# A tower of token norm, attention and graph-routed experts: the end in two halves, the window read earlier, the first rows earlier

## The chip, the cores and the metric

One Trainium2 chip, one core of it. The metric is the device time of one execution in microseconds (us); 716.91 us is the median of three runs of the kernel before.

## The reference, cut to what matters

4096 tokens (32 tiles of 128) with D = 64 features go through three stages.

```python
x = concat(h_q[idx], clip(outcomes), clip(log1p(abs(times))))   # 66 features and a bias
h = layernorm(x @ W_proj.T + b) * g + b                          # token part
h = h + linear_attention(layernorm(h))                           # 8 heads of 32, causal in 128 tokens
xf = layernorm(h)
# graph attention: 262144 edges (src, dst) over 16384 nodes drawn, clipped to the 4096 rows that exist
e  = leaky_relu(a_src[src] + a_dst[dst]);  ee = exp(e - segment_max(e))
agg = segment_sum(h_gat[src] * ee / segment_sum(ee)) + b_gat     # 4 heads x 4 experts
scores = layernorm(agg).mean(heads);  w = softmax(top2(scores))
out = h + sum_e w_e * (gelu(xf @ W1[e] + b1[e]) @ W2[e] + b2[e]) # 4 experts
```

## The kernel before, in words

One program for five engines that meet by semaphores; the order on each engine is written out by hand. TensorE does products and transposes, VectorE the norms, sorts and scans, ScalarE the evacuations of PSUM and all exp, gelu, sqrt, GpSimd the indirect gathers and scatters (one DMA of 128 rows each), SyncE all other DMAs.

**Start** (0 to 45 us). SyncE issues indices, features (`outcomes`, `times`), constants, parameters, the nine weights (L357), the two edge arrays of 1 MB (L358, L359), two fills, and only then the two feature rows `cat_t` (L369), which wait for VectorE's `feats_done`. TensorE begins with `vo` (eight products of weights, L711) when all weights are there, then the first group's transposes (L719) and its token product (L733), which needs the feature rows. ScalarE's `clamp_term` (L592) stands between the first group's attention inputs and the second group's evacuations.

**Middle** (45 to 372 us). Eight groups of 512 tokens: token norm, keys and queries, attention, second norm, node table (`tab`, `a_dst`). Into VectorE's gaps go the edge keys, their sorting in rows (`fill`), and from the fifth group on the merge of one chunk of kept keys (`chunk`). `node_part(7)`, the last, comes after the second norm of the last group. SyncE then stores the last nodes' rows (L385, L386), and after them the sorted keys (L404), waits, reads a window of 128 x 132 keys back (L411), and VectorE reads it (L1416 to L1421).

**Window** (372 to 656 us). GpSimd gathers 132 columns of source rows (L518), between them 32 scatters (L514). TensorE does nine steps of expert work (`experts()`: a group of 512 nodes is four steps: two for the gelu layer, two for the output layer), counts the window's keys as products of one-hot codes (L845), and six turns of clamped keys, each followed by one step. VectorE then takes the 132 columns in four groups q of 40, 40, 38, 14: scores, running maximum, exponentials by ScalarE (L659, L660), running sums, store (L431). Ahead of the exponentials of q = 1 and q = 2 ScalarE takes four expert steps each (`EXPERTS_SCANNING`). After q = 3 follow the carry between partitions, `clamped_part` (L1387 to L1335), the fades, and on TensorE and ScalarE the last nine expert steps. GpSimd pulls 32 tiles of segment ends (L532).

**End** (656 to 711 us). All on VectorE, for 32 tiles at once: the merge of `carried`, `add_b2` (L1406), masks and merge of `pulled`, the gate (L1554 to L1594, with Sqrt and Exp from ScalarE), and the result in three pieces (L1601, L1603), of which ScalarE scales nine tiles (L686).

`further(engine, which, body)` is a loop for later turns that is not entered with these inputs; the engine reads its bound and jumps over the body.

Of the kernel before, what the change touches and what calls it, by code (L numbers as in the profile page):

```python
# [26 lines left out]
P = 128  # L27
N_TOK, D, N_Q = 4096, 64, 25000
NT = N_TOK // P
# [16 lines left out]
AD_COLUMN = 66  # L46
# [21 lines left out]
N_VAR = 3 * NG + 1  # L68
# [5 lines left out]
EXPERTS_FIRST, EXPERTS_COUNTING, EXPERTS_SCANNING = 9, 1, 4  # L74
# [12 lines left out]
FIRST_PULLED = 24  # L87
# [7 lines left out]
RESULT_VEC, RESULT_ACT = ((0, 12), (12, 23)), (23, 32)  # L95
# [3 lines left out]
VEC_TURN = 71  # L99
# [38 lines left out]
def build(nc, A, out):  # L138
    with ExitStack() as ctx:
# [73 lines left out]
        pulled = cut([NT, SROW])  # L213
        gate = cut([16, NT])
# [51 lines left out]
        nonempty = sb("nonempty", [P, NT])  # L266
# [59 lines left out]
        order = ["vo", ("turn", 0), ("token", 0)]  # L326
# [21 lines left out]
        def _(sp):  # L348
            sp.dma_start(q_idx[:], A["idx"]).then_inc(S("idx_in"), 16)
            sp.dma_start(feats[:, 0, :], A["outcomes"]).then_inc(S("feats_in"), 16)  # L350
            sp.dma_start(feats[:, 1, :], A["times"]).then_inc(S("feats_in"), 16)
            sp.dma_start(const[:], A["const"]).then_inc(S("const_in"), 16)
            sp.dma_start(par[:], A["par"].to_broadcast([P, B_WIDTH])).then_inc(S("par_in"), 16)
            for dst, name in ((w_tok, "w_tok"), (half_of(w_kq, 0), "w_kq"), (half_of(w_kq, 1), "w_kq"),
                              (w_vt[:, :, 0:D], "w_vt"), (w_vt[:, :, D:], "w_vt"), (w_o, "w_o"),
                              (w_hid[:], "w_hid"), (w_outp[:], "w_outp"), (w_gat[:], "w_gat")):
                sp.dma_start(dst, A[name]).then_inc(S("weights_in"), 16)  # L357
# [9 lines left out]
            sp.wait_ge(S("feats_done"), 2)  # L367
            for r in range(2):
                sp.dma_start(cat_t[D + r:D + r + 1, :], feats[:, r, :]).then_inc(S("cat_rows"), 16)  # L369


            sp.wait_ge(S("const_in"), 16)
            sp.wait_ge(S("cat_rows"), 32)
# [22 lines left out]
            store_nodes(range(3, NG))  # L396
# [10 lines left out]
            def window(i, later):  # L407
# [38 lines left out]
            for n, (a, b) in enumerate(RESULT_VEC + (RESULT_ACT,)):  # L446
                sp.wait_ge(S("result"), n + 1)
                sp.dma_start(view[:, a:b], h2[:, a:b, :]).then_inc(S("stored"), 16)
            sp.wait_ge(S("stored"), 16 * (len(RESULT_VEC) + 1))
# [3 lines left out]
        def _(pool):  # L453
# [42 lines left out]
            pool.wait_ge(S("adrow_written"), 16 * NG)  # L496
            pool.wait_ge(S("zero_written"), 16)

            def window(i):
                def wait(name, value):  # L500
# [5 lines left out]
                pool.indirect_dma_start(out=ad_first[:], out_offset=None, in_=d_adrow,  # L506
                                        in_offset=bass.IndirectOffsetOnAxis(i_first[:, 0:1], 0))\
                    .then_inc(S("ad_first_in"), 16)
                for f in range(SW):
                    if f == AD_COLUMN:  # L510

# [12 lines left out]
                for t in range(NT):  # L524
                    if t == NT // 4:
# [6 lines left out]
                    pool.indirect_dma_start(out=pulled[:, t, :], out_offset=None, in_=d_seg,  # L532
                                            in_offset=bass.IndirectOffsetOnAxis(i_end[:, t:t + 1], 0))\
                        .then_inc(S(f"pulled_in{t // FIRST_PULLED}"), 16)
                wait("turn_done", every(i, 1, 1))

            window(0)
            further(pool, 2, window)
# [3 lines left out]
        def _(act):  # L542
# [51 lines left out]
            evacuate("vo", (w_vo, ACT.Copy, whole))  # L594
            token_part(0)
            key_terms()
            for g in range(NG):
# [9 lines left out]
                if g == 0:  # L607
                    clamp_term()
# [5 lines left out]
                for b in range(TG * g, TG * g + TG):  # L614
# [8 lines left out]
                    if b % 2 == 0:  # L623
                        for c in (b, b + 1):
                            evacuate(("values", c), (vals[:, c % 4, :, 0:D], ACT.Copy, lambda v: v.rearrange("p (h e) -> p h e", h=H)))
                    if g and b == TG * g + 1:
# [23 lines left out]

# [1013 lines left out]
```

## Time and profile before

| | |
|---|---|
| median of three runs | 716.91 us (715.95 to 722.56) |
| the profiled execution | 713.16 us, of which the span 711.3 us |
| busy: TensorE, VectorE, ScalarE, GpSimd | 475.4, 509.1, 172.2, 273.7 us |
| mean granted TensorE clock | 0.607 of 2.4 GHz |

Each part of the argument is read from one stage: the profile page gives the shares of the chain that ended last, the timeline the order, the table by stretches what is busy in a stage. "L" and a number is a line of the kernel before. A name such as `arena` is a buffer in which many tiles lie.

### The profile page before, as it was taken

The page shows a single profiled execution, that of the slowest core. Times are in us where ns is not written, and L with a number is a line of the kernel's source. Part 1 is how long each engine was busy: PE and PEld are TensorE (multiplying, and loading weights), DVE is VectorE, ACT ScalarE, POOL GpSimd, SP SyncE. Part 2 cuts the span into 40 slices and gives each one's busy share as a digit, 9 for nine tenths or more (in the row PEclk, how much of TensorE's full clock was granted, in tenths as well). Part 3 has the DMA queues.
Part 4 walks back from the last instruction along what each step waited for, and adds up shares of the span by engine and source line. Part 5 has one row for each costly group of instructions (what it writes and reads, how often), then busy time and mean ns, then how long its engine had stood idle before and what let it go on. Part 6 is the DMA issues. An engine that isn't in the chain of part 4 may idle for free.

```text
span 711.3 us, 7600 instructions
## 1 busy us (share of the span) xinstructions
PE 475.4 (67%) x2343; PEld 337.6 (47%) x2343; DVE 509.1 (72%) x1948; ACT 172.2 (24%) x300; POOL 273.7 (38%) x260
## 2 busy tenths in 40 slices
PE   2363765768698786866859998199999783477000
PEld 2242545446475565653735665177766552344000
DVE  3559999999886778888846921998770465730888
ACT  1461330413333151524212200000000242032023
POOL 4324032240301210010003777777787776475000
PEclk9976675755757585768755555555555555555555
DMA  7000002000000000000002110000000112020002
GB/s 236 20 7 7 1 0 71 1 7 4 5 7 1 11 1 3 1 3 1 4 1 41 9 9 8 9 4 3 3 6 8 25 36 62 15 32 9 0 2 59
DMA packets 28931, 13.09 MB, mean 18 GB/s; under 512 B 22906, under 2 KB 26825, under 8 KB 28498
## 3 DMA queue, kind: packets, MB, share of 16 engines
q1 hardware_dynamic: 21522, 9.64, 5.2%
q0 software_dynamic: 7360, 2.89, 3.7%
q8 instruction: 20, 0.33, 0.2%
q14 instruction: 29, 0.24, 0.1%
HBM read 8.15 MB, written 5.02 MB: 19 GB/s over the span
## 4 chain that ended last, share of the span: by engine, by line
DVE 44%; POOL 26%; PE 12%; issue 10%; ACT 3%; DMA 2%; SPq 2%; POOLq 0%; DVEq 0%; ACTq 0%
POOL arena L518 19%; POOL d_ad L514 5%; PE ps L756 4%; DVE h L1142 4%; POOL stat L471 3%; DVE nv L1140 3%; DVE ck L1195 2%; DVE key_a L1000 2%; DVE key_a L1001 2%; PE ps L870 2%; DVE key_b L1000 2%; DVE ck L1196 2%; DVE key_b L1001 2%; PE ps L859 2%; DVE cen L1098 1%
## 5 line engine op out<-in xcount | busy, mean ns | idle before, releaser
L518 POOL DMA_INDIRECT arena<-d_tab,si x132 | 134.7, 1020 | 40.2 <-issue 40.2
L471 POOL TENSOR_TENSOR stat<-stat,half 128x4 f32<-128x4 f32 x24 | 32.1, 1338 | 282.0 <-DVE stat L1101 282.0
L756 PE MATMUL ps<-y_exp,arena 128*128 128x65 f32 x512 | 90.3, 350 | 60.9 <-DVE nv L1140 60.9
L845 PE MATMUL ps<-arena 128*128 128x128 bf16 x450 | 113.5, 432 | 18.3 <-DVE arena L1303 18.3
L756 PEld LDWEIGHTS ps<-y_exp,arena 128*128 128x128 f32 x512 | 88.1, 267 | 71.7 <-issue 68.9
L845 PEld LDWEIGHTS ps<-arena 128*128 128x128 bf16 x450 | 78.4, 175 | 55.3 <-DVE arena L1303 18.5
L554 ACT ACTIVATE arena<-ps 128x512 f32<-128x512 f32 (+2 forms) x65 | 36.8, 571 | 146.7 <-PE ps L859 93.8
L859 PE MATMUL ps<-arena,w_hid 65*128 65x512 f32 x64 | 58.5, 1079 | 9.0 <-ACT arena L554 9.0
L870 PEld LDWEIGHTS ps<-w_outp,arena 128*128 128x128 f32 x256 | 55.6, 331 | 13.8 <-ACT arena L554 13.6
L870 PE MATMUL ps<-w_outp,arena 128*128 128x64 f32 x256 | 56.7, 420 | 4.1 <-ACT arena L554 4.1
L619 ACT ACTIVATE arena<-ps 128x1024 f32<-128x1024 f32 x32 | 32.8, 1024 | 93.0 <-PE ps L822 93.0
L1303 DVE TENSOR_SCALAR arena<-lb 128x128 bf16<-128x128 bf16 (+1 forms) x448 | 50.4, 217 | 6.7 <-PE ps L845 6.4
L1303 DVE TENSOR_SCALAR arena<-tb 128x128 bf16<-128x128 bf16 (+1 forms) x448 | 51.4, 222 | 0.0
L460 POOL DMA_INDIRECT arena<-in_h_q,q_idx x32 | 37.1, 1159 | 11.3 <-issue 8.7
L532 POOL DMA_INDIRECT arena<-d_seg,i_end x32 | 30.6, 957 | 19.9 <-DMA d_seg<-arena 10.4
L645 ACT ACTIVATE y_exp<-ps 128x512 f32<-128x512 f32 x16 | 9.6, 599 | 112.7 <-PE ps L870 112.7
L514 POOL DMA_INDIRECT d_ad<-a_dst,i_start x32 | 33.0, 1032 | 9.8 <-issue 9.8
L859 PEld LDWEIGHTS ps<-arena,w_hid 65*128 65x128 f32 x64 | 19.4, 326 | 33.9 <-ACT arena L554 18.8
L1142 DVE TENSOR_REDUCE h<-nv 128x64 f32<-128x512 f32 x32 | 32.9, 1028 | 1.1
L819 PE MATMUL ps<-y_exp 128*128 128x256 bf16 x128 | 27.0, 351 | 8.8 <-DVE arena L1131 8.5
L822 PE MATMUL ps<-arena 32*128 32x128 f32 x512 | 31.1, 372 | 0.0
L796 PE MATMUL ps<-arena 64*128 64x512 f32 x64 | 29.4, 1068 | 0.7 <-ACT arena L554 0.7
(284 smaller groups left out, 699.3 us busy)
## 6 DMA issues: line engine op xcount, KB each, us to landing
arena<-d_tab,si POOLq DMA_INDIRECT x132, 2.4
arena<-in_src SPq DMA_DIRECT2D x1, 1024.0 KB, 7.6
arena<-in_dst SPq DMA_DIRECT2D x1, 1024.0 KB, 10.1
d_blocks<-key_a SPq DMA_DIRECT2D x1, 1024.0 KB, 4.5
d_seg<-arena SPq DMA_DIRECT2D x2, 480.0 KB, 2.6
arena<-in_h_q,q_idx POOLq DMA_INDIRECT x32, 2.8
d_ad<-a_dst,i_start POOLq DMA_INDIRECT x32, 2.1
arena<-d_seg,i_end POOLq DMA_INDIRECT x32, 2.4
```

The lines of the kernel that those rows point to most:

```text
L460: pool.indirect_dma_start(out=emb[:, t, :], out_offset=None, in_=A["h_q"], in_offset=bass.IndirectOffsetOnAxis(q_idx[:, t:t + 1], 0))\
L471: pool.tensor_tensor(stat[:, 2, :], stat[:, 1, :], half[:, 0:TG], ALU.pow).then_inc(S("rstd_ready"), 1)
L514: pool.indirect_dma_start(out=d_ad, in_=a_dst[:, t, :], in_offset=None, out_offset=bass.IndirectOffsetOnAxis(i_start[:, t:t + 1], 0), boun ...
L518: pool.indirect_dma_start(out=rows[:, f, :], out_offset=None, in_=d_tab, in_offset=bass.IndirectOffsetOnAxis(si[:, f:f + 1], 0))\
L554: last = act.activation(out_, view(ps[:, (done - 1) % 2, :]), func)
L619: act.activation(att[:, b % 2], ps[:, 4:8, 0:2 * P].rearrange("p j (m s) -> p j m s", m=2), ACT.Relu).then_inc(S("att_ready"), 1)
L756: last = pe.matmul(ps[:, 2 + m, j * (D + 1):(j + 1) * (D + 1)], att[:, b % 2, j, m, :], vals[:, b % 4, h, :], start=True, stop=True)
L845: ins = pe.matmul(ps[:, bank_, 0:P], lo[:, f::n], hi[:, f::n], start=first and f == 0, stop=last and f == n - 1)
L859: pe.matmul(bank(("hidden", g, x)), w_hid[:, x * HID:(x + 1) * HID], x2_t[:, g * GW:(g + 1) * GW], start=True, stop=True).then_inc(S("bank ...
L870: last = pe.matmul(ps[:, 4 + n % 2, k * 256 + x * D:k * 256 + (x + 1) * D], hid[:, x, (2 * q + k) * P:(2 * q + k + 1) * P], w_outp[:, x * ...
L1142: then(dve.tensor_reduce(h2[:, b, :], nv[:].rearrange("p m j e -> p e (m j)"), X, ALU.add))
L1303: last = TS(rows_[:, j * columns:(j + 1) * columns], bits[:, 0:columns], float(j), None, ALU.is_equal)
```

## The change

Four edits.

1. **Start.** Parameters come second. `w_tok`, a row of ones (a DMA, in place of VectorE's memset of `cat_t`), and the three weights of `vo` come ahead of the feature rows; then the feature rows; then the other weights and the edge arrays. TensorE waits for each weight apart, and does `vo` behind the first transposes. ScalarE does one tiny Exp ahead of the first token evacuation. `clamp_term` comes after the first pair of value evacuations.
2. **Keys.** SyncE stores the sorted keys and reads the window back before it stores the last nodes' rows. VectorE reads the window ahead of `node_part(7)`. GpSimd's gather of `ad_first` comes at column 4.
3. **Expert work and clamped part.** Four expert steps also ahead of q = 3 and two ahead of the chain; `clamped_part` in two pieces ahead of q = 2 and q = 3 (a generator), half of `add_b2` ahead of q = 3 and half before the merge of `carried`.
4. **End.** Merge of `pulled`, gate and result for tiles 0 to 15, then for 16 to 31; in each half ScalarE scales six tiles.

```diff
-EXPERTS_FIRST, EXPERTS_COUNTING, EXPERTS_SCANNING = 9, 1, 4
+EXPERTS_FIRST, EXPERTS_COUNTING, EXPERTS_SCANNING = 9, 1, (0, 4, 4, 4)
+EXPERTS_CHAINED = 2
-RESULT_VEC, RESULT_ACT = ((0, 12), (12, 23)), (23, 32)
+PARTS = ((0, 16), (16, 32))
+ACT_GATED = (6, 6)
+B2_FIRST = 16
 # SyncE
             sp.dma_start(q_idx[:], A["idx"]).then_inc(S("idx_in"), 16)
+            sp.dma_start(par[:], ...)                      # then times, outcomes, const
+            sp.dma_start(w_tok, A["w_tok"]).then_inc(S("w_tok_in"), 16)
+            sp.dma_start(cat_t[FEATS - 1:FEATS, :], A["const"][0:NT, C_ONE:C_ONE + P]).then_inc(S("cat_rows"), 16)
+            ...                                            # w_vt twice, w_o
+            sp.wait_ge(S("feats_done"), 2)
+            for r in range(2):
+                sp.dma_start(cat_t[D + r:D + r + 1, :], feats[:, r, :]).then_inc(S("cat_rows"), 16)
+            ...                                            # w_kq, w_hid, w_outp, w_gat, then src, dst
-            store_nodes(range(3, NG))
+            store_nodes(range(3, NG - 1))
...
                 sp.dma_start(wk[:], d_keys[...])
                 if not later:
+                    store_nodes((NG - 1,))
                     sp.wait_ge(S("tab_written"), 16 * NG)
 # ScalarE
                 evacuate(("turn", g), ...)
+                if g == 0:
+                    evacuate("vo", (w_vo, ACT.Copy, whole))
+                    act.wait_ge(S("biases_set"), 1)
+                    act.activation(fade[:, 0, 0, 0:1], biases[:, 0:1], ACT.Exp)
                 evacuate(("token", g), ...)
...
                 for q in range(GROUPS):
-                    if first and 0 < q < GROUPS - 1:
-                        for _ in range(EXPERTS_SCANNING):
+                    if first:
+                        for _ in range(EXPERTS_SCANNING[q]):
                             next(expert_work, None)
+                    if first and q == GROUPS - 2:
+                        fade_of("fade_shift", 1).then_inc(S("faded"), 1)
...
+                if first:
+                    for _ in range(EXPERTS_CHAINED):
+                        next(expert_work, None)
                 act.wait_ge(S("chain_shift"), every(i, 1, 1))
 # TensorE, after the clamped counts
-                for _ in range((GROUPS - 2) * EXPERTS_SCANNING):
+                for _ in range(sum(EXPERTS_SCANNING) + EXPERTS_CHAINED):
                     next(expert_work)
 # VectorE
-            then(dve.memset(cat_t[D:FEATS, :], 1.0))
...
             second_norm(NG - 1)
+            further(dve, 1, later_chunk)
+            read_window(0)
             node_part(NG - 1)
-            further(dve, 1, later_chunk)
...
+                    if not later and q == GROUPS - 2:
+                        clamped_work = clamped_part()
+                        next(clamped_work)              # up to the shift of its fade
+                    if not later and q == GROUPS - 1:
+                        next(clamped_work, None)        # the faded sums
+                        add_b2(slice(0, B2_FIRST))
...
                 if not later:
-                    clamped_part()
+                    add_b2(slice(B2_FIRST, NT))
                 dve.wait_ge(S("carry_in"), every(i, 16, 16))
                 merge(carried, ...)
-                ...                                     # add_b2, masks and merge of pulled
...
+            for n, (a, b) in enumerate(PARTS):
+                t, size = slice(a, b), b - a
+                dve.wait_ge(S(f"pulled_in{n}"), 16 * size)
+                masked(pulled[:, t], nonempty[:, t], t)
+                merge(pulled, "part_faded", n + 1, t, "part_shift", True)
+                ...                                     # the gate and the result, as before, of tiles t
```

## Rows read from the trace of the kernel before

**Rows 1.** The page: shares of the span of the chain that ended last, by engine.

```profile
DVE 44%; POOL 26%; PE 12%; issue 10%; ACT 3%; DMA 2%; SPq 2%; POOLq 0%; DVEq 0%; ACTq 0%
```

**Rows 2.** Busy by stretch: us; us and count of PE, PEld, DVE, ACT, POOL; clock; DMA.

```profile
11.80:16.60 4.80, 4.63 (x20) 4.02 (x20) 0.00 (x0) 0.65 (x2) 1.15 (x2) 1.00 0.99 377
45.00:120.00 75.00, 45.40 (x312) 32.04 (x310) 72.29 (x111) 19.49 (x31) 22.43 (x13) 0.66 0.06 18
```

**Rows 3.** Timeline of the start: start, us, engine, line, idle before and its releaser.

```profile
7.33 0.94 POOL L460 DMA_INDIRECT arena<-in_h_q,q_idx  x1 [0.30 <-issue]
7.81 0.50 DVE L954 TENSOR_SCALAR lows<-lows,par 32x128 f32<-32x128 f32 x1
10.66 1.71 SPq L369 DMA_DIRECT2D arena<-lows  x2
20.00 1.97 PE L733 MATMUL ps<-arena 67*128 67x64 f32 x8 [3.49 <-DMA arena<-lows]
31.17 2.29 DVE L981 TENSOR_TENSOR key_a<-arena 128x2048 f32<-128x2048 int32 x1
35.82 1.28 ACT L606 ACT_TABLE_LOAD   x1
40.47 2.05 ACT L592 ACTIVATE arena<-key_a,biases 128x2048 f32<-128x2048 f32 x1
```

**Rows 4.** DMA issues: KB each and median us from issue to landing.

```profile
arena<-in_dst SPq DMA_DIRECT2D x1, 1024.0 KB, 10.1
arena<-in_h_q,q_idx POOLq DMA_INDIRECT x32, 2.8
par<-in_par SPq DMA_DIRECT2D x1, 233.0 KB, 3.8
```

**Rows 5.** Waits from 371 to 560 us: who for whom, us, times, longest.

```profile
DVE clamped L1309 <- PE ps L845: 25.1, 1, 25.1
```

**Rows 6.** Timeline of the window: TensorE's steps, the keys' read, counts, last q.

```profile
371.01 7.19 PE L859 MATMUL ps<-arena,w_hid 65*128 65x512 f32 x8
380.18 0.23 DVE L1416 CAST ki<-wk 128x132 int32<-128x132 f32 x1 [7.80 <-DMA wk<-d_keys]
404.00 31.76 PE L845 MATMUL ps<-arena 128*128 128x128 bf16 x130
594.53 1.28 ACT L659 ACT_TABLE_LOAD   x1
602.42 0.26 DVE L1464 TENSOR_TENSOR arena<-arena 128x56 f32<-128x56 f32 x1 [0.80 <-DMA arena<-d_tab,si]
605.41 3.14 DVE L1487 TENSOR_TENSOR_SCAN arena<-arena 128x14 f32<-128x14 f32 x20
```

**Rows 7.** Timeline of the last expert work, the last pull, and VectorE behind them.

```profile
616.91 3.52 PE L870 MATMUL ps<-w_outp,arena 128*128 128x64 f32 x16
652.09 0.94 POOL L532 DMA_INDIRECT arena<-d_seg,i_end  x1 [0.30 <-issue]
656.43 0.23 DVE L1332 COPY acc_m<-new_m 128x128 f32<-128x128 f32 x1 [26.91 <-ACT fade L672]
677.63 0.28 DVE L1554 TENSOR_SCALAR new_m<-acc_s 128x128 f32<-128x128 f32 x1 [2.91 <-issue]
```

**Rows 8.** Stretches as in rows 2: clamped part, add_b2, merge, gate, result.

```profile
617.60:628.20 10.60, 6.82 (x19) 4.21 (x19) 9.11 (x22) 3.27 (x5) 8.35 (x8) 0.50 0.37 46
659.25:668.00 8.75, 0.00 (x0) 0.00 (x0) 8.69 (x2) 0.00 (x0) 0.00 (x0) 0.50 0.00 0
668.00:674.75 6.75, 0.00 (x0) 0.00 (x0) 5.77 (x16) 1.70 (x2) 0.00 (x0) 0.50 0.00 0
677.60:691.32 13.72, 0.00 (x0) 0.00 (x0) 12.70 (x36) 1.82 (x3) 0.00 (x0) 0.50 0.00 1
691.32:708.50 17.18, 0.00 (x0) 0.00 (x0) 16.71 (x14) 8.71 (x36) 0.00 (x0) 0.50 0.19 44
```

**Rows 9.** A gather of GpSimd beside VectorE's key arithmetic in the start.

```profile
32.46 2.37 POOL L460 DMA_INDIRECT arena<-in_h_q,q_idx  x1 [0.30 <-issue]
```

More of the change, by code:

```diff
@@ L665, in window @@
                 if first:
-                    act.wait_ge(S("fade_shift"), 1)
-                    act.activation(fade[:], fade[:], ACT.Exp).then_inc(S("faded"), 1)
                     for _ in expert_work:
                         pass
-                for n in range(2):
-                    act.wait_ge(S("fade_shift"), every(i, 2, 2 + n))
-                    act.activation(fade[:], fade[:], ACT.Exp).then_inc(S("act_scan"), 1)
+                    fade_of("fade_shift", 2).then_inc(S("act_scan"), 1)
+                else:
+                    for n in range(2):
+                        fade_of("fade_shift", every(i, 2, 1 + n)).then_inc(S("act_scan"), 1)
             for _ in range(EXPERTS_FIRST + HIST_TURNS * EXPERTS_COUNTING):
@@ L1400, in clamped_part @@
                 masked(clamped, hist[:], slice(0, NT))
-                merge(clamped, "faded", 1)
+                shift(clamped)
+                mine, own = own, before
+                yield
+                dve.wait_ge(S("faded"), 1)
+                before, own = own, mine
+                add_faded(clamped)
                 own = before
             def add_b2(tiles):
-                dve.wait_ge(S("y_read"), tiles.stop // 2)
+                dve.wait_ge(S("y_read"), (tiles.stop + 1) // 2)
                 then(TT(y_exp[:, tiles], y_exp[:, tiles], across(B_B2, NE_EXP * D, tiles.stop - tiles.start), ALU.add))
@@ L1531, in window @@
                 if not later:
-                    clamped_part()
+                    add_b2(slice(B2_FIRST, NT))
                 dve.wait_ge(S("carry_in"), every(i, 16, 16))
-                merge(carried, "act_scan", every(i, ACT_TURN, GROUPS + 2))
-                if not later:
-                    add_b2(slice(0, NT))
-                for n, tiles in enumerate((slice(0, FIRST_PULLED), slice(FIRST_PULLED, NT))):
-                    size = tiles.stop - tiles.start
-                    dve.wait_ge(S(f"pulled_in{n}"), every(i, 16 * size, 16 * size))
-                    masked(pulled[:, tiles], nonempty[:, tiles], tiles)
-                merge(pulled, "act_scan", every(i, ACT_TURN, GROUPS + 3))
+                merge(carried, "act_scan", every(i, ACT_TURN, GROUPS + 1 if later else GROUPS + 2))
+                if later:
+                    for n, (a, b) in enumerate(PARTS):
+                        dve.wait_ge(S(f"pulled_in{n}"), every(i, 16 * (b - a), 16 * (b - a)))
+                    masked(pulled_late, nonempty_late[:], slice(0, NT))
+                    merge(pulled_late, "act_scan", every(i, ACT_TURN, GROUPS + 2))
                 dve.memset(c_(2)[:, 0:1], 0.0).then_inc(S("turn_done"), 1)
                 dve.wait_ge(S("turn_done"), every(i, 1, 1))
-                assert own.n == VEC_TURN + (not later), own.n
+                assert own.n == (VEC_TURN if later else VEC_FIRST), own.n
             turns = number(dve, 2)
@@ L1578, in _ @@
-            soft = gate[:, 8:12, :]
-            TT(soft, score, gate[:, 1, :].unsqueeze(1).to_broadcast([P, NE_EXP, NT]), ALU.subtract).then_inc(S("soft_shift"), 1)
-            ahead = agg2.rearrange("p t c -> p (t c)").rearrange("p (x t) -> p x t", t=NT)
-            pairs = [(o, ahead[:, NE_EXP * (o - 1):NE_EXP * o - o, :]) for o in range(1, NE_EXP)]
-            for o, higher in pairs:
-                ins = TT(higher, score[:, o:, :], score[:, :NE_EXP - o, :], ALU.is_gt)
-            then(ins)
```

263 lines of the change are left out of this document (151 added, 112 removed).

## The prediction

> **What bounds the kernel now.** First the chain that ended last: 44% of the span on VectorE, 26% on GpSimd [rows 1]. That is an average; the bound changes by stage. *Start*: the first token product begins at 20.00 us, held by the feature rows' transfer, whose issues began at 10.66, behind the edge arrays, one of which took 10.1 us to land [rows 3, 4]. *Middle*: between 45 and 120 us VectorE is busy 72.29 of 75 us [rows 2], so what reaches its first long instructions earlier moves everything behind it. *Window*: GpSimd stands on the chain, but that is one of two routes that end nearly together. VectorE's last group of columns waits just 0.80 us for the last gather [rows 6]; ahead of it VectorE had stood 25.1 us for TensorE's counts of keys [rows 5], and TensorE's chain starts with the expert steps at 371.01 and is still in them until 404.00, without looking at the window [rows 6]. *Tail*: at 652.09 the last pull is issued, but VectorE goes on only at 656.43, having stood 26.91 us for the fade's exponential, which ScalarE's program puts behind the last expert step [rows 7]. From there VectorE works alone to 708.5.
>
> **Start, term by term.** *Feature rows.* Now SyncE's first 18 issues fill 0.7 to 10.66 [rows 3], 0.55 each. The parameters, issued second at 1.25 and 3.8 us in landing [rows 4], are there at 5.1; VectorE's arithmetic from L954 [rows 3] to the last clip took 1.3 us, so `feats_done` comes near 6.4, when SyncE has done the ten issues ahead of that wait (6.2). The two row issues take 1.71 us [rows 3] and end at 8.1. Landing without bulk ahead is not shown for them: between the 2.8 us of a gather beside the same loads [rows 4] and the 8.4 us from their last issue to 20.00, behind the edge arrays. I take 2.8, the row without the edge arrays: 10.9. TensorE is busy anyhow: the fourth gather, issued at 7.33, is there at 10.1; transposes and `vo`, 4.63 us of work together [rows 2], end at 14.8, which hides a landing of up to 6.7 us. Token product: 14.8 instead of 20.00 [rows 3]; the Exp's load (1.28 us) behind `vo`'s evacuation ends just after the product and costs 0.2: **-5.0**. *The load* at 35.82 then no longer stands among the attention inputs [rows 3]: **-1.3**. *`clamp_term`* (2.05 us at 40.47 [rows 3]) leaves the way to the second token product, which waited for the evacuation behind it; 0.2 is overlap: **-1.8**. It moves in front of attention's second tile, which VectorE, hardly idle from here on [rows 2], reaches only behind the second group's norm and the key arithmetic; it costs nothing (2 us if that cover were gone). *Edge arrays*: five issues behind the rows, the second array is issued near 11.5 and lands, by its 10.1 us [rows 4], at 21.6; two activations of 2.05 us later, at 25.7, the first key operation may start; VectorE, 5.0 earlier than 31.17 [rows 3], reaches it at 26.2. That is a cover of 0.5 us; if landing is 2 us later, 1.5 us of gain is gone. The memset removed and the DMA of ones added lie beside all this.
>
> Sum of the start **-8.1**; ends -2 (rows land as slowly as now and edge arrays hold the keys) and -10. I carry it whole through the middle, where every transfer starts from a semaphore of the same chain and shifts with it.
>
> **Keys ahead of the nodes' table.** The window's read, at 380.18 now [rows 6], can follow the second norm; gathers, which also wait for the node table, begin some 8 us earlier. What gets faster triggers nothing: TensorE's steps begin at the same place, and the one-hot codes that it wants at 404.00 were ready before. The last gather now costs 0.80 us [rows 6], and other work is put there. **0**; ends -0.8 and +1 (a jump over a loop body, 2.91 us at its dearest [rows 7], now stands ahead of the read, and both ahead of `node_part(7)`; together about 4 us, as long as VectorE waited there for the nodes' evacuation).
>
> **Expert work.** Nine of 32 steps were left for the tail; now three. In the time of the kernel before: up to q = 1 nothing changes. Ahead of q = 2 VectorE gets the clamped part, 10.2 us of 10.6 [rows 8], less its sums (2.9, by the formula below): 7.3. But there it stood 6.7 us for ScalarE's steps, which end in the load at 594.53 [rows 6]; q = 2 ends at 602.7 instead of 601.6 (602.42 less its wait). Ahead of q = 3 come the sums, 2.9, and 8.7/2 = 4.4 of `add_b2` [rows 8]; the scores, as before 2.0, end at 612.0. ScalarE meanwhile does four steps from 597.5: the first is ready, two take TensorE 7.2 and one 3.5 us [rows 6, 7], evacuations between them 1.9, the load 1.28: 611.4. So q = 3, from 602.42 to 608.55 in the trace [rows 6], ends at 616.1, **7.6 later**, and pulls with it: the last is issued at 659.7 [rows 7], there at 662.5. TensorE's two chained steps end as `ends` is ready. Now the gain: it takes up the remaining steps at 616.9 + 7.6 = 624.5 [rows 7]; 3.6 and twice 3.5 of products, 1.9 of evacuations: the last ends at **637** instead of 654.7 (656.43 less a load and the exponential).
>
> **End.** From 637 VectorE: half of `add_b2` 4.4, merge of `carried` 4.3, the jump 2.9 [rows 7], to 648.6. For a half: an instruction of n columns takes about 0.16 us + 1.04 ns x n here (640 columns 0.82, 32 columns 0.18), and 0.03 between. Gate, 13.7 us [rows 8]: 31 instructions one after another at 0.19 fixed are 5.9, the rest halves: 9.8. Masks and merge, 6.7 [rows 8], without the copy: 3.8. Result: ten tiles' product 2.8, their sums 3.4, the sums of ScalarE's six tiles 2.4: 8.6; ScalarE's 24 activations at 8.71/36 = 0.24 [rows 8] take 5.8 and are hidden. A half: 22.2. The first has its pulls by 642.5 and runs from 648.6 to 670.8; the second has them at 662.5 and ends at 693.0. With the last store as before, 2.8: 695.8 against 711.3, **-15.5**; ends -8 (a held tail, below) and -19 (two halves without their doubled fixed cost of some 4 us). Halving itself only loses; the expert steps pay.
>
> ScalarE's switches between Exp and Gelu rise, three pairs for one in this stretch. In the trace one costs the 1.28 us of its load [rows 3, 6], and the next activation follows within 0.02 us. The Trainium skill (ScalarE: Activation LUTs, What ACT_TABLE_LOAD costs) puts a drain of about 1.38 us beside every load; by that, four loads more on the way to the last step and one fewer at the start give an estimate of +4 and a time of about 697. The trace's spacing decides against it.
>
> **Sum**: -8.1 + 0 - 15.5 = -23.6 against the profiled 713.16 us. That execution lies 3.75 below the median 716.91; from the median, 693.
>
> **Rivals.** *The start's gain is lost* in the middle, where TensorE's granted clock is a mean 0.66 [rows 2] and may fall into another pattern; -2 + 0 - 15.5: about 699. *The tail is held*: ScalarE's third batch and the two chained steps stand ahead of exponentials that VectorE needs; if each batch takes some 4 us more than the products allow, the last step ends near 645: -8.1 - 8, about 701. For it speak the 6.7 us that VectorE stood at q = 2 for such a batch. *Gathers do bound the window*: then some 7 us more come off, 686; against it stand the 25.1 us for the counts.
> *Slower: pulls locked out.* VectorE now works through from 637 to 671 beside the pulls, which before ran against an idle VectorE. A gather beside key arithmetic took 2.37 us instead of 0.94 [rows 9]. If pulls could be issued only in VectorE's gaps, the first half's last five would come behind `add_b2` and merge (11 us late) and the second's 16 at 1.25 us behind the first half: its 22 us would start 31 us late, 726 before the start's gain, 718 with it, and 722 from the median. It decides beyond 8.3 us of slack (662.5 to 670.8), and takes the whole gain at 32. Against it: pulls beside 0.83 us instructions in the clamped part kept their pace of 1.25 us but for 0.3. The Trainium skill (SBUF - State Buffer, Who interferes with whom) has VectorE and GpSimd share a port pair by an exclusive lock for a whole instruction, but exempts `tensor_tensor` from stalling descriptor generation; nearly all of this work is of that kind.
>
> **Chances.** Forecast as told (687 to 698) 0.58; start lost 0.15; tail held 0.14; gathers' gain 0.04; pulls locked out 0.04; several losses that end within 1% 0.05. Range: 684 to 706, which leaves out the lock, the joint losses, and little else. What this kernel's runs can tell from no change is about 1%: faster by more (under 709.7) 0.90, within 0.06, slower 0.04.
>
> **What would show it.** Right: first token product near 15, second group's norm near 37, last expert evacuation 17 us earlier against the window's start than now, VectorE's 26.91 us wait gone, TensorE's counts in the window as long as now, last gather earlier with no effect. Wrong: token product still waiting for `lows`; q = 3's exponential later than 8 us behind; VectorE waiting for pulls between the halves; a half above 24 us.

## The result and the profile after

The median is **687.12 us** (four runs, 685.45 to 687.74), against 718.64 us for the kernel before, timed alongside: a ratio of 0.9554, with an interval of 0.9501 to 0.9606. (Ratios here leave out runs more than 1.5% above the fastest run of their kernel; the spread itself is a subject below.) The profiled execution took 685.45 us with a span of 683.5, that is 27.8 off the span of before, where the sum had 23.6.

The chain that ended last, on the page of the kernel after, answers to [rows 1]:

```profile
DVE 50%; PE 38%; ACT 4%; POOL 3%; issue 3%; DMA 1%; DVEq 0%; ACTq 0%; SPq 0%; POOLq 0%
```

GpSimd had 26% of the chain and has 3%; TensorE had 12% and has 38%. So the gathers, one of the window's two routes, have left the chain, and the route over TensorE's counts is alone on it. Rows from the timeline of the kernel after that answer to [rows 3, 6, 7] (start, us, engine, line; in brackets the idle time before and its releaser):

```profile
15.10 1.97 PE L767 MATMUL ps<-arena 67*128 67x64 f32 x8
26.37 2.28 DVE L1018 TENSOR_TENSOR key_a<-arena 128x2048 f32<-128x2048 int32 x1
37.41 0.42 DVE L1133 TENSOR_REDUCE stat<-arena 128x4 f32<-128x256 f32 x1 [2.18 <-ACT arena L571]
...
360.27 0.23 DVE L1330 CAST ki<-wk 128x132 int32<-128x132 f32 x1 [3.02 <-issue]
360.86 7.19 PE L900 MATMUL ps<-arena,w_hid 65*128 65x512 f32 x8
365.46 1.06 POOL L530 DMA_INDIRECT arena<-d_tab,si  x1 [8.66 <-DMA d_tab<-tab]
393.85 31.77 PE L886 MATMUL ps<-arena 128*128 128x128 bf16 x130
...
601.61 3.14 DVE L1558 TENSOR_TENSOR_SCAN arena<-arena 128x14 f32<-128x14 f32 x20
625.22 4.43 DVE L1472 TENSOR_TENSOR y_exp<-y_exp,par 128x4096 f32<-128x4096 f32 x1 [11.31 <-ACT y_exp L666]
626.37 4.10 POOL L545 DMA_INDIRECT arena<-d_seg,i_end  x1 [0.30 <-issue]
636.76 0.23 DVE L1369 TENSOR_TENSOR arena<-arena,nonempty 128x64 f32<-128x64 f32 x1 [2.85 <-issue]
651.44 2.73 POOL L545 DMA_INDIRECT arena<-d_seg,i_end  x1 [0.31 <-issue]
658.95 0.22 DVE L1369 TENSOR_TENSOR arena<-arena,nonempty 128x64 f32<-128x64 f32 x1
```

The token product starts at 15.10 for 20.00, the first key operation at 26.37 for 31.17, the norm of the second group (L1133) at 37.41 for 45.43. TensorE's first expert step is at 360.86 for 371.01, VectorE's read of the window at 360.27 for 380.18, the first gather at 365.46 for 383.51: the gathers gained 8 us on TensorE. The last scans start at 601.61; before it was 605.41, without the four expert steps that now stand ahead of them. So the gathers' head start on VectorE's last group of columns grew by some 14 us. From 625.22 VectorE does half of `add_b2`, the carry, a jump of 2.85, and two halves, 636.76 to 658.95 and on to 681.0, when the last sums end: 22.2 and 22.0 us. Ahead of the second half there is no wait for pulls.

VectorE's wait for the counts, in the waits from 371 to 560 us, is what it was in [rows 5]:

```profile
DVE clamped L1360 <- PE ps L886: 24.3, 1, 24.3
```

Stage by stage, each as the change against the profile before:

| stage, its end read at | predicted | measured |
|---|---|---|
| start: norm of the second group | -8.1 | -8.0 |
| middle: first expert step | 0 | -2.1 (371.01 to 360.86 is -10.15) |
| counts: VectorE's first use of `d_ad` (561.82 to 551.07) | 0 | -0.6 |
| window: last expert evacuation (654.68 to 625.19) | -17.7 | -18.7 |
| end: the span's end (58.3 after the last evacuation, for 56.6) | +2.2 | +1.7 |
| sum | -23.6 | -27.8, but for rounding |

Against the sum that is 4.2 us too much. The median lies 5.9 below the forecast of 693; the rest of that distance is the draw of the profiled execution, which lay 3.75 us below the median before (716.91) and lies 1.67 below it after.

### The profile page after: what moved, and what is told of

The parts are those of the page before. It is cut to its first block, busy times and chain, and to the rows that moved or that the text cites. A ratio compares the mean times of both kernels' runs of the same rounds, so it can differ in the third digit from the quotient of the medians.

```text
span 683.5 us, 7671 instructions
## 1 busy us (share of the span) xinstructions
PE 466.0 (68%) x2343; PEld 331.4 (48%) x2343; DVE 509.3 (75%) x1993; ACT 183.7 (27%) x322; POOL 283.5 (41%) x260
## 4 chain that ended last, share of the span: by engine, by line
DVE 50%; PE 38%; ACT 4%; POOL 3%; issue 3%; DMA 1%; DVEq 0%; ACTq 0%; SPq 0%; POOLq 0%
PE ps L886 16%; PE ps L911 8%; PE ps L900 7%; DVE h L1179 4%; DVE nv L1177 3%; POOL stat L482 3%; DVE ck L1232 3%; DVE key_a L1037 3%; PE ps L792 3%; DVE key_a L1038 2%; DVE ck L1233 2%; DVE arena L1354 2%; DVE arena L1168 2%; DVE key_b L1037 2%; DVE key_b L1038 2%
## 5 line engine op out<-in xcount | busy, mean ns | idle before, releaser
L530 POOL DMA_INDIRECT arena<-d_tab,si x132 | 128.8, 976 | 48.6 <-issue 40.0
L792 PEld LDWEIGHTS ps<-y_exp,arena 128*128 128x128 f32 x512 | 86.5, 263 | 72.1 <-issue 68.9
L911 PEld LDWEIGHTS ps<-w_outp,arena 128*128 128x128 f32 x256 | 55.5, 331 | 13.8 <-ACT arena L571 13.6
L911 PE MATMUL ps<-w_outp,arena 128*128 128x64 f32 x256 | 56.6, 421 | 4.1 <-ACT arena L571 4.1
L526 POOL DMA_INDIRECT d_ad<-a_dst,i_start x32 | 43.9, 1371 | 9.8 <-issue 9.8
L545 POOL DMA_INDIRECT arena<-d_seg,i_end x32 | 35.9, 1121 | 27.8 <-DMA d_seg<-arena 18.4
L900 PEld LDWEIGHTS ps<-arena,w_hid 65*128 65x128 f32 x64 | 19.4, 328 | 29.1 <-issue 14.9
L859 PEld LDWEIGHTS ps<-arena 32*128 32x128 f32 x512 | 23.5, 249 | 9.8 <-issue 9.8
```

What stands on the lines that cost most here:

```text
L526: pool.indirect_dma_start(out=d_ad, in_=a_dst[:, t, :], in_offset=None, out_offset=bass.IndirectOffsetOnAxis(i_start[:, t:t + 1], 0), boun ...
L530: pool.indirect_dma_start(out=rows[:, f, :], out_offset=None, in_=d_tab, in_offset=bass.IndirectOffsetOnAxis(si[:, f:f + 1], 0))\
L792: last = pe.matmul(ps[:, 2 + m, j * (D + 1):(j + 1) * (D + 1)], att[:, b % 2, j, m, :], vals[:, b % 4, h, :], start=True, stop=True)
L859: last = pe.matmul(ps[:, 4 + j, m * P:(m + 1) * P], kq[32 * j:32 * j + 32, m, k * P:(k + 1) * P], kq[32 * j:32 * j + 32, 2 + m, k * P:(k + ...
L900: pe.matmul(bank(("hidden", g, x)), w_hid[:, x * HID:(x + 1) * HID], x2_t[:, g * GW:(g + 1) * GW], start=True, stop=True).then_inc(S("bank ...
L911: last = pe.matmul(ps[:, 4 + n % 2, k * 256 + x * D:k * 256 + (x + 1) * D], hid[:, x, (2 * q + k) * P:(2 * q + k + 1) * P], w_outp[:, x * ...
```

## The experiments

### The start alone

The kernel before with the edits of the start (order of the loads, `vo` behind the first transposes, tiny Exp, place of `clamp_term`) and nothing else.

```diff
 # on the kernel before
-order = ["vo", ("turn", 0), ("token", 0)]
+order = [("turn", 0), "vo", ("token", 0)]
 ...                         # part 1 of the change, whole
```

> The kernel before with the edits of the start alone (order of SyncE's first issues, TensorE's separate waits, the tiny Exp, clamp_term later). Theory A (the prediction's term, carried whole): first token product near 15.1 us, second group's norm near 37.4 us as in the changed kernel, TensorE's first expert step 8 to 10 us earlier than 371.0, span 8 to 10 us under before's. Theory B (the start's gain is absorbed in the middle): first steps as early, but the first expert step less than 4 us earlier and the span within 4 us of before's.

Median 707.73 us (712.90, 706.43, 709.03, 704.17), ratio 0.9888 [0.9795, 0.9981]. The profiled run is the slowest of them, span 711.1 for 711.3 before. Yet its first expert step is at 361.49: the 9.5 us were there at the window's start, and gone at its end. The timeline and the waits (who for whom: us, times, longest) show where:

```profile
372.55 13.58 POOL L511 DMA_INDIRECT ad_first<-d_adrow,i_first  x1 [15.13 <-DVE i_first L1434]
372.59 6.69 DVE L1316 TENSOR_SCALAR arena<-lb 128x132 bf16<-128x132 bf16 x64
379.19 6.68 DVE L1316 TENSOR_SCALAR arena<-tb 128x132 bf16<-128x132 bf16 x64
385.79 0.22 DVE L1356 TENSOR_SCALAR ki<-key_b 128x128 int32<-128x128 f32 x1
...
602.16 0.26 DVE L1477 TENSOR_TENSOR arena<-arena 128x56 f32<-128x56 f32 x1 [8.88 <-DMA arena<-d_tab,si]
```

```profile
DVE arena L1477 <- DMA arena<-d_tab,si: 16.3, 2, 8.9
```

One indirect DMA, which takes 0.94 us in the kernel after, took 13.58: it began with a train of 128 of VectorE's one-hots, which follow each other without a gap, and ended with the train. Such a DMA is called held below, and its time a hold. All 132 gathers and 32 scatters stand behind it on GpSimd, another lost 3.9 us (4.83 at 516.18), and the last gather was issued at 599.68, as in the profile before (599.88). VectorE then waited 16.3 us for gathers. So an early start is worth only as much as the gathers keep up. It was not expected that one instruction could be held so long. The traces of the kernel before and of the kernel after have holds too:

```profile
520.79 8.50 POOL L518 DMA_INDIRECT arena<-d_tab,si  x1 [0.30 <-issue]
```

```profile
475.25 5.86 POOL L526 DMA_INDIRECT d_ad<-a_dst,i_start  x1 [0.30 <-issue]
493.08 7.27 POOL L526 DMA_INDIRECT d_ad<-a_dst,i_start  x1 [0.30 <-issue]
```

Before, the last group of columns then stood 0.80 us for the last gather. After, the last gather is issued at 588.17, VectorE takes up that group at 598.62, and no wait is left. So the near tie of the two routes in the profile before had a hold of 8.50 us in it.

### The end in one part, the experts early

```diff
-PARTS = ((0, 16), (16, 32));  ACT_GATED = (6, 6)
+PARTS = ((0, 32),);           ACT_GATED = (12,)
```

> The changed kernel with its end in one piece of 32 tiles (ScalarE scales 12 of them). Theory A (the prediction: halving only loses its doubled fixed cost, the expert steps pay): some 4 us faster than the changed kernel, span near 679. Theory B (pulls decide: in the changed order the last of them lands about 20 us behind the last expert step, and the first half's 22 us of VectorE lie beside them): masks start only when the last pull has landed, near 654 us, and behind it come masks 2.2, merge 4.2, gate 13.7, result 15.3 and store 2.8 us: span near 692, 9 us slower than the changed kernel.

Median 694.50 us (693.26 to 695.79), ratio 0.9722 [0.9636, 0.9809], span 692.0. Waits of VectorE from 600 us on:

```profile
DVE arena L1369 <- DMA arena<-d_seg,i_end: 19.5, 1, 19.5
DVE y_exp L1472 <- ACT y_exp L666: 11.3, 1, 11.3
```

VectorE is through with the carry at 634.5, when a good half of the pulls are issued, and stands 19.5 us for the last. Two halves are worth 7.4 us here (694.50 to 687.12, not timed side by side; the spans differ by 8.5), although VectorE works 44.2 us for them (636.76 to 681.0) and 34.8 for one part (653.97 to 688.8).

### The experts late, the end in two halves

```diff
-EXPERTS_SCANNING = (0, 4, 4, 4);  EXPERTS_CHAINED = 2
+EXPERTS_SCANNING = (0, 4, 4, 0);  EXPERTS_CHAINED = 0
```

> The changed kernel with the expert steps placed as before (four each ahead of q = 1 and q = 2, none ahead of q = 3 and of the chain, nine left for the tail); halves, clamped part and add_b2 stay as in the changed kernel. Theory A (the expert steps bound the tail): the last expert evacuation comes 25 us later (near 651 instead of 625.2), everything behind it with it, span near 709. Theory B (the pulls bound the tail): the steps left end beside the pulls, span at most 6 us over the changed kernel's 683.5.

Median 708.89 us (ten runs, eight of them from 707.06 to 710.43, one at 716.45, one at 724.26), ratio 0.997 [0.992, 1.002]; span 705.2. VectorE's wait for the last expert evacuation, 11.31 in the kernel after, is

```profile
DVE y_exp L1472 <- ACT y_exp L666: 33.5, 1, 33.5
```

and at its end (647.12) GpSimd issues the last pull (647.23), so halving has next to nothing to hide. Without the early expert steps the rest of the change is worth next to nothing by this ratio, which takes of the kernel before the lower part of its spread.

### The keys in their old order

The kernel after, with the last nodes' rows stored ahead of the sorted keys again, and `node_part(7)` ahead of the window's read.

```diff
-            store_nodes(range(3, NG - 1))
+            store_nodes(range(3, NG))
 ...
-            read_window(0)
             node_part(NG - 1)
+            read_window(0)
```

> The changed kernel with the sorted keys stored and the window read behind the last nodes' rows, and node_part(7) ahead of VectorE's read, as before. Theory A (TensorE's steps bound the window, the read does not): first gather 7 to 9 us later, last gather as much later but still ahead of q = 3's scores at 598.6; span within 1.5 us of the changed kernel's. Theory B (gathers bound the window): span 5 to 8 us over the changed kernel's.

686.10, 686.72, 697.64 and 698.60 us. The profiled run is the first: span 684.3 for 683.5, first expert step at 360.83. In the profiled runs the edit makes 0.8 us. Two of the four runs here are some 11 us longer than the other two, and none of the four of the kernel after is; of the two long ones there is no trace. The profiled run's gathers had two long holds, and still landed in time:

```profile
454.61 5.86 POOL L529 DMA_INDIRECT arena<-d_tab,si  x1 [0.30 <-issue]
...
474.63 6.11 POOL L525 DMA_INDIRECT d_ad<-a_dst,i_start  x1 [0.30 <-issue]
```

### The start and the keys

The kernel after with the end in one part and the experts late, both as above. (The expectation says that only start and keys are left of the change; the clamped part in two pieces and half of `add_b2` ahead of q = 3 stand at their new places too.)

> The changed kernel with the end in one part and the experts at the places they had before: of the change only the start and the keys' read ahead are left. The start alone gained its 9.5 us up to the first expert step (361.49 for 371.01), and gave them back ahead of the last scans (605.15 for 605.41), where VectorE waited 16.3 us for gathers; one indirect DMA of GpSimd there took 13.58 us instead of 0.94, from the start to the end of two trains of VectorE's one-hots. Theory A (the read ahead is worth what such held gathers cost, since it starts the gathers some 18 us sooner): span 700 to 704, the four runs within 5 us of each other, last gather issued before 592, VectorE waits under 1 us for gathers. Theory B (the read ahead is worth nothing, and the start alone lost its time elsewhere): median 706 to 709 with runs from 704 to 713, as for the start alone, and VectorE still waits over 5 us for gathers.

Median 699.23 us; four runs from 698.67 to 700.24, and the profiled one at 716.18. So both theories were half right: with an earlier read four of five runs lie together, near 699, and one does not. The profiled run is the exception, and its timeline on GpSimd from 450 to 502 us and on VectorE beside the first of these rows shows why:

```profile
452.13 13.55 POOL L526 DMA_INDIRECT d_ad<-a_dst,i_start  x1 [0.30 <-issue]
...
471.27 10.59 POOL L526 DMA_INDIRECT d_ad<-a_dst,i_start  x1 [0.30 <-issue]
...
489.89 10.48 POOL L526 DMA_INDIRECT d_ad<-a_dst,i_start  x1 [0.30 <-issue]
```

```profile
452.17 6.70 DVE L1354 TENSOR_SCALAR arena<-lb 128x128 bf16<-128x128 bf16 x64
458.75 6.68 DVE L1354 TENSOR_SCALAR arena<-tb 128x128 bf16<-128x128 bf16 x64
465.32 0.24 DVE L1404 TENSOR_SCALAR ki<-key_b 128x128 int32<-128x128 f32 x1
```

```profile
DVE arena L1535 <- DMA arena<-d_tab,si: 14.9, 2, 8.8
```

Three holds add 31.7 us to what the three would have taken (34.62 less 2.9). The first lasts from the train's start to 465.68, where the train ends at 465.4; the others end at 481.86 and 500.37, and the trains beside them at 480.87 and 500.11. The last gather was issued at 613.42 and VectorE stood 14.9 us for gathers. That such a chain of accidents, and not another mechanism, separates 716 from 699 us is read from one trace; the next run tests it.

### The trains broken

The kernel with the old keys' order, whose runs split into 686 and 698, with a wait of VectorE on its own last one-hot after every 16.

```diff
 for j in range(OH):
     last = TS(rows_[...], bits[...], float(j), None, ALU.is_equal)
+    if j % 16 == 15 and j < OH - 1:
+        then(last)
```

> The changed kernel with the keys in their old order (its four runs: 686.10, 686.72, 697.64, 698.60), and VectorE's trains of 64 one-hots broken after every 16 by a wait on its own last instruction. Theory A (an indirect DMA of GpSimd is held until VectorE's train ends, and whether one is caught is chance): no indirect DMA between 360 and 600 longer than 2.5 us (a train of 16 lasts 1.7), where six profiles had one or two of 3.3 to 13.6 us each, and four runs within 4 us, at 686 to 691: the breaks themselves cost 6 waits a turn over 33 turns, some 0.06 us each, 12 us of VectorE, in front of which it now waits 24 us for counts. Theory B (the long ones come of the DMA queue, not of VectorE's trains): one or two of over 4 us stay, and the runs spread over 10 us again.

Median 687.13 us, runs 686.42, 687.13, 689.02, 687.12. Between 360 and 600 us the longest indirect DMA is

```profile
451.23 1.96 POOL L529 DMA_INDIRECT arena<-d_tab,si  x1 [0.30 <-issue]
```

and the last gather was issued at 585.91 instead of 594.04. No run is at 697 or 698 here; with two of four there before, four runs alone would be weak evidence, and the trace without a long hold is the stronger one. VectorE's wait for counts is still 23.6 us, so the breaks hide there. A hold does not always last as long as the train. Of the 25 of 3 us or more beside unbroken trains in all the traces here, 20 ended 0.1 to 1.0 us behind the train's end, and five, the one of 5.86 us at 454.61 above among them, ended inside the train, where VectorE has no gap. Why those came through, and what decides which DMA is caught, stays open; it differs from trace to trace.

### The second half of the bias addition, split

The kernel after waits 11.31 us for the last expert evacuation and then adds for 4.43. First run: tiles 16 to 27 ahead of the wait for the carry, 28 to 31 between the two steps of its merge. Second run: also one expert step of TensorE in the gap behind `ends`, and the carry's scatter two pulls earlier.

```diff
-                    add_b2(slice(B2_FIRST, NT))
+                    add_b2(slice(16, 28))
                 dve.wait_ge(S("carry_in"), every(i, 16, 16))
-                merge(carried, "act_scan", ...)
+                shift(carried)
+                add_b2(slice(28, NT))
+                dve.wait_ge(S("act_scan"), ...)
+                add_faded(carried)
 # second run, besides
+                if first: next(expert_work)          # TensorE, behind ends_turned
-                    if t == NT // 4:
+                    if t == NT // 4 - 2:
```

> The changed kernel, with the second bias addition to the y_exp of the nodes 16 to 31 in two: tiles 16 to 27 ahead of VectorE's wait for the carry, tiles 28 to 31 between the two steps of the merge. In the changed kernel VectorE idles 11.31 us for the last expert evacuation and then adds for 4.43 us, on the path. Theory A (the path goes through the last evacuation and this addition): about 4 us off the profiled span, 679 to 680.5 from 683.5. Theory B (the pulls of the second half bind next: the last was issued at 651.44, and read some 2.5 to 3 us later): at most 3 us, 680.5 to 682, with a wait of VectorE for the pulls. Theory C (the wait only moves to the carry): nothing, 683 to 684.

> As the one before, and two more moves: TensorE's expert step stands in the gap behind its turn of the run ends, and the carry's scatter is issued two pulls earlier. Theory A (last evacuation and carry bind together): 6 to 7.5 us off the span, 676 to 677.5. Theory B (only the addition was on the path): the same as the one before, 679 to 680.5. Theory C (pulls bind): the same as the one before or slower, with VectorE waiting for the pulls.

Medians 683.43 (683.09 to 684.24, and 687.55 for the profiled one) and 683.27 us (682.48 to 685.16); ratios 0.9592 [0.9475, 0.971] and 0.9599 [0.9473, 0.9725]. The first gives some 3.7 (687.12 to 683.43, not timed side by side); its profiled run, span 685.7, had holds of 10.54, 5.21, 3.80, 5.22 and 4.16 us, and waited 4.9 us for gathers. The second gives no more. Its waits of VectorE from 605 us on, and the timeline behind the longer one, say why:

```profile
DVE new_m L1387 <- DMA arena<-d_carry: 8.2, 1, 8.2
DVE arena L1371 <- DMA arena<-d_seg,i_end: 3.5, 2, 2.8
```

```profile
614.32 3.35 DVE L1474 TENSOR_TENSOR y_exp<-y_exp,par 128x3072 f32<-128x3072 f32 x1
615.49 3.06 POOL L540 DMA_INDIRECT d_carry<-carry,i_carry  x1 [0.30 <-issue]
```

The evacuation has left the path; the carry's scatter, held until the addition beside it was done, and the pulls behind it took its place.

### All of it, with the first addition in pieces

```diff
 # second run above, with the broken trains, and
-                    add_b2(slice(16, 28))
+                    for b in range(16, 28, 4):
+                        add_b2(slice(b, b + 4))      # each is waited on
```

> The changed kernel with three things together: the bias addition split and the experts' step in the gap (683.27 for the median of four runs), the one-hots' trains broken after every 16, and the first piece of the split addition in three pieces of 4 tiles, each waited on. In the run before this one the carry's scatter was held 3.06 us by the undivided addition of 3.35, and VectorE then waited 8.24 us for the carry and 2.8 for pulls. Theory A (whatever GpSimd issues beside a long VectorE instruction or train waits for its end): no indirect DMA of over 2.5 us before 640, the carry's scatter some 2 us earlier, span 679 to 680, median 680.5 to 682, and the runs within 4 us of each other. Theory B (breaks cost VectorE what they save): the same median as without them, 683, or up to 1 us more.

Median **681.02 us** (680.34 to 682.31), ratio 0.9599 [0.9522, 0.9676]; span 679.7. It was not timed beside the kernel after, whose four runs (685.45 to 687.74) all lie above its four. The scatter and VectorE's wait for the carry:

```profile
614.72 3.75 DVE L1476 TENSOR_TENSOR y_exp<-y_exp,par 128x1024 f32<-128x1024 f32 x3
615.89 1.02 POOL L540 DMA_INDIRECT d_carry<-carry,i_carry  x1 [0.30 <-issue]
```

```profile
DVE new_m L1389 <- DMA arena<-d_carry: 4.9, 1, 4.9
```

Beside the same addition in three pieces the scatter takes 1.02 us for 3.06. VectorE still waits 4.5 us for pulls and 4.9 for the carry, so GpSimd's chain of pulls and scatter is what the next change would have to shorten.

### The start, one edit undone at a time

The kernel after with, in turn, the feature rows back behind the bulk, without the tiny Exp, and with `clamp_term` back ahead of the second group.

```diff
 # 1
-            sp.wait_ge(S("feats_done"), 2); ...      # moved behind src and dst
 # 2
-                    act.activation(fade[:, 0, 0, 0:1], biases[:, 0:1], ACT.Exp)
 # 3
+                if g == 0:
+                    clamp_term()                     # ahead of the second group's evacuations
```

> The changed kernel with the feature rows' copies back behind the bulk of the inputs; one look at the start. Theory A (the first token product waits for the feature rows, which queue behind the bulk): it starts near 20 for 15.10 and the norm of the second group near 42.4 for 37.41: 5 of the 8.0 us come from here. Theory B (the order of the weights' loads gives it): it starts before 17.

> The changed kernel without the tiny Exp that loads ScalarE's table early; one look at the start. Theory A (the load of 1.28 then stands in front of the first group's Exp, on the path): norm of the second group near 38.7 for 37.41. Theory B (ScalarE has room there): 37.4 as it is.

> The changed kernel with the clamped term back ahead of the second group's work; one look at the start. Theory A (its VectorE time of 1.8 us stands on the path again): norm of the second group near 39.2 for 37.41. Theory B (VectorE waits there anyway): 37.4 to 37.8.

One run each. The norm of the second group, at 37.41 in the kernel after, in these three:

```profile
42.83 0.42 DVE L1133 TENSOR_REDUCE stat<-arena 128x4 f32<-128x256 f32 x1 [1.84 <-ACT arena L571]
```

```profile
38.19 0.42 DVE L1131 TENSOR_REDUCE stat<-arena 128x4 f32<-128x256 f32 x1 [1.65 <-ACT arena L571]
```

```profile
39.19 0.42 DVE L1133 TENSOR_REDUCE stat<-arena 128x4 f32<-128x256 f32 x1 [4.06 <-ACT arena L571]
```

That is 5.4, 0.8 and 1.8 us, in sum 8.0, which is what the start gave in that trace. With the rows late the token product starts at 20.99. But the nine other traces with the whole start, all run for other questions, have this norm anywhere from 36.42 to 37.47. So each of the three numbers is good to about 1 us: that the rows carry most is shown, and the 0.8 of the tiny Exp is not clear of that spread. (`clamp_term`, of which the third expectation says that it is VectorE's time, is ScalarE's.)

## Why the prediction was right, and where not

**Right: the start**, 8.0 us for 8.1, and each of its three terms to 0.5. That close a fit is in part luck: with the norm of the second group between 36.42 and 37.47 in the traces with this start, it might as well have read 9.0. **Right: the expert steps.** The last scans of q = 3 end at 604.75, which against VectorE's first use of `d_ad` is 6.95 us later than before, where the working had 7.6; the last expert evacuation is, by the same measure, 18.7 us earlier for 17.7. The three batches did not hold VectorE: for the exponentials of the four groups it stood 7.5 us in all, 5.8 at most, and before 13.8 and 6.7. **Right: a half** of the end, 22.2 and 22.0 us for 22.2, from instruction counts and a fixed cost of 0.19.

**Too small: the middle.** "I carry it whole" left out 2.1 us that came on top. The granted clock rose in two quarters of it. Before, from 126 to 208 and from 208 to 290 us, and after, each 8 us earlier (us; us and count of PE, PEld, DVE, ACT, POOL; clock; DMA):

```profile
126.00:208.00 82.00, 62.41 (x380) 45.38 (x378) 74.91 (x179) 25.45 (x44) 19.39 (x15) 0.65 0.04 5
208.00:290.00 82.00, 62.82 (x408) 45.98 (x405) 63.94 (x196) 30.24 (x57) 10.40 (x10) 0.67 0.03 4
```

```profile
118.00:200.00 82.00, 54.64 (x382) 39.21 (x378) 75.44 (x181) 27.91 (x49) 19.27 (x15) 0.74 0.03 5
200.00:282.00 82.00, 55.69 (x430) 43.75 (x430) 65.31 (x198) 30.00 (x56) 10.41 (x10) 0.81 0.03 4
```

TensorE was busy 14.9 us less in these 164. The clock had been a rival with the other sign (its pattern takes the gain). But the higher clock is not what the gain needs. In the trace of the last combined run, "All of it", the first expert step comes at 360.52, 10.5 us earlier than before, of which 8.8 stand at the norm of the second group (36.62), with the clock of before and TensorE as busy as before:

```profile
118.00:200.00 82.00, 61.51 (x380) 43.47 (x376) 74.91 (x180) 25.93 (x45) 19.27 (x15) 0.67 0.03 5
200.00:282.00 82.00, 65.98 (x430) 49.70 (x428) 65.91 (x198) 31.50 (x59) 10.39 (x10) 0.68 0.03 4
```

So 1.7 us came there without it, and the start alone had 9.5 at the same place. What brings them is open.

**Wrong: "halving itself only loses; the expert steps pay."** Two of the prediction's own numbers stood against it: VectorE ready for the pulls at 648.6, the last pull there at 662.5. In one part VectorE would have stood for the last pull, by these numbers 13.9 us; it did, 19.5. The four combinations, each with start and keys early, show that neither edit can be priced alone:

| median, us | experts late | experts early |
|---|---|---|
| one part | 699.23 | 694.50 |
| two halves | 708.89 | 687.12 |

With the experts late the halves cost 9.7 us; with the experts early they bring 7.4. Of the 9.7, the traces show 8.4: from the last expert evacuation to the end of the span it is 58.1 us in halves (647.09 to 705.2) and 49.7 in one part (664.66 to 714.4).

```profile
664.06 0.60 ACT L666 ACTIVATE y_exp<-ps 128x512 f32<-128x512 f32 x1 [2.54 <-PE ps L911]
```

VectorE works 44.1 us for two halves there and 34.8 for one part. So the doubled fixed cost is over 9 us of VectorE, which the prediction put at some 4, though its halves of 22.2 were right. The 1.3 us that are left are no more than such runs differ by: the two kernels were not run side by side, and the trace in one part is that of its longest run. The sum was right because it was made for both edits together.

**Right in the profile, open in the median: "keys ahead of the nodes' table: 0".** In the profiled runs it is 0.8. But one profile is one draw. In the kernel before, all 33 runs taken along with these studies lie between 707.09 and 732.78 us; the four of the kernel after lie within 2.3. In the profile of before GpSimd's chain ends just when VectorE wants it [rows 6, the 0.80 us], so there a further hold goes straight into the end time. In the kernel after it has 8 us of room, which the keys gave together with the expert steps that keep VectorE longer. (The spread of before has not been traced run by run; that holds make it is argued from the traces with holds, one of them of a run at 716, and from the broken trains.) The prediction saw the two routes end nearly together and did not ask how much either varies, nor that the 8.50 us of one gather stood in the one profile that it had. The rival "gathers do bound the window", with a chance of 0.04 and 686 us, may be in part what the longer runs of before do. The 25.1 us wait for the counts, which was held against it, does not speak against it: that wait comes early in the window, and the gathers finish at its end. That the start alone gained nothing in its profiled run is shown by its trace.

**The rival with the lock**: its mechanism is there, its price is not. A pull beside `add_b2` took 4.10 us for 0.94, and one beside the first half's product 2.73. Both ended 0.8 us after VectorE's instruction did. Between instructions under 1 us pulls kept their pace of 1.25 but for some 0.6 in all. Of the slack of 8.3 us for the second half some 3.5 were left: the last pull, issued at 651.44, is done at 654.17; in the run in one part VectorE went on 1.3 us after the end of the last pull (651.72, 0.94 us; 653.97); the half starts at 658.95. The prediction leaned in part on the exemption of `tensor_tensor` that the Trainium skill states, its reason marked as inferred (SBUF — State Buffer, Who interferes with whom). The rows of 4.10 and 3.06 us contradict it for an indirect DMA. Another sentence of the same section fits them: a VectorE instruction with two inputs in SBUF contends with a GpSimd instruction that reads SBUF, and these DMAs read their row numbers there. No run here varies the inputs, so that this is the reason is not shown.

**The drain beside a table load** did not show. In the kernel after the next activation starts 0.01 us behind the end of a load:

```profile
603.61 1.28 ACT L571 ACT_TABLE_LOAD   x1 [1.20 <-PE ps L900]
604.90 1.09 ACT L571 ACTIVATE arena<-ps 128x512 f32<-128x512 f32 x2
```

The last expert evacuation came 1 us sooner than forecast, with all the added loads ahead of it.

## What to carry to other kernels

Where two routes end within a microsecond of each other, one profile does not price a change of either: ask how much each route varies from run to run, and read the trace of a long run too. Here a queue of short DMAs on GpSimd ran better with gaps in VectorE's program; a wait after every 16 instructions, in a stage where VectorE waits anyway, cost nothing that these runs can tell, and the spread was 2.6 us with it for 12.5 without (four runs each). Two edits that work on the same wait (here the last expert step and the last pull) are priced together, never one by one.

## What the runs showed of the hardware

- An indirect DMA issued by GpSimd can be held for a whole train of back-to-back VectorE instructions, 13.58 us for 128 of 0.105 us each, not just for one of them. Most DMAs beside such trains are not (60 of 69 in the kernel after took under 1.1 us); in profiles with unbroken trains one to five a window were held for 3 us or more. The Trainium skill (SBUF — State Buffer, Who interferes with whom) has the lock held for one instruction; here 20 of 25 such holds beside trains lasted to the train's end, and with a wait of VectorE on itself after every 16 the longest hold beside them was 1.96 us in one trace and 2.22 in another.
- A single long `tensor_tensor` (2.82 to 4.43 us) holds one too, to 0.8 or 0.9 us past its end (4.10, 3.06 and 2.73 us for 0.94); beside the same work in pieces of 1.2 us, each waited on, it took 1.02 us, in one trace.
- Where VectorE jumps over a loop body that is not entered, ahead of the window's read and of the first half, it stood 3.02 and 2.85 us (360.27 and 636.76 in the kernel after).
